# Fewer waits on TensorE, loops of twelve steps in place of four, and next places loaded in mid step: a four-layer graph network on one core

## Chip, core and metric

One core of a Trainium2 chip runs the whole program. The metric is the device time of one execution in microseconds (us). TensorE multiplies matrices, VectorE (DVE in the profile), ScalarE (ACT) and GpSimd (POOL) do the rest, SyncE (SP) issues most DMAs. Each engine has a sequencer that takes its instructions in order, and that also carries out branches, register arithmetic, loads of registers from memory, and waits.

## What is computed

A graph of 2048 nodes with 64 features and 65536 edges sorted by their target goes through four layers, each followed by a residual sum and a layer norm. The reference, cut to what matters here:

```python
x = _layernorm(x + _L0_gnn_ref(...))   # attention by node pairs
x = _layernorm(x + _L1_gnn_ref(...))   # GATv2: edge logits, softmax over each target's edges
x = _layernorm(x + _L2_gnn_ref(...))   # edge network, mean over each target's edges
x = _layernorm(x + _L3_gnn_ref(...))   # mean of neighbours
# L1
m = leaky_relu(xl[src] + xr[dst] + e, 0.2);  logits = einsum('ehc,hc->eh', m, att[0])
alpha = softmax of logits over the edges of one dst
agg = segment_sum(alpha[:, :, None] * xl[src], dst)
# L2
m = relu(concat([hid[src], hid[dst]]) @ W1 + b1) @ W2 + b2
s = segment_sum(m, dst);  out = s / max(cnt, 1)
```

## The kernel before

The edges are cut into 528 tiles of at most 128 edges, each with targets in one block of 128 nodes, and four tiles make a **step**: `NQ` = 132 steps. Three stages run over all 132 steps, and their loops are what the change touches.

- **Stage l1** (420 to 925 us of the span) makes the logits. GpSimd gathers the source rows of three of the four tiles (L476, `adj<-xl_table,idx`, `gather`), and TensorE takes the fourth tile's rows by 48 small matmuls (`take_near`, L543: 16 blocks of nodes, three bf16 parts each) from a matrix of marks `ohS` that VectorE makes (L1258, in four cuts per step). TensorE also takes the target rows with marks `ohT` (`target`, L532) and projects the edge attributes (L707) after a transpose (L700) that ScalarE copies (L940). VectorE adds (L1317, semaphore `l1_z`), and SyncE writes the rows out (`xl_rows<-adj`) for the next stage.
- **Stage l1b** (1002 to 1166 us) sums the weighted rows per target: `sum1b`, L766, four fp32 matmuls per step into the PSUM tensor `acc`, each at a *place* (the column block of the tile's targets). VectorE makes the marks (L1264) and the weighted rows (L1417), ScalarE the weights (L975). There are four buffers of each.
- **Stage l2** (1222 to 1803 us) is the edge network. TensorE's step `step2` does, in this order: 48 matmuls of `near2` for the next step (L543); then for each of four tiles three `target` matmuls of the next step (L532) and the sum of this step (L830, fp32); after the second tile a transpose (L794); at the end the projection `project_near2` (L798), whose semaphore `l2_ga` lets VectorE add (L1457), after which ScalarE applies the relu (L992, L993; semaphore `l2_relu`), for which the sum L830 waits.

The places are numbers in SBUF (`slotB`). `bring_places` (L525) has TensorE's sequencer load four (or eight) of them into registers, by a register operation and a TENSOR_LOAD. `done(eng, name, m)` (L270) makes an engine wait until a semaphore has counted past step `m`.

`steps(eng, body)` writes the first four steps out and then a hardware loop of 32 turns of four steps (L276), on TensorE, VectorE and ScalarE for all three stages and on SyncE for l1b. GpSimd's gathers and SyncE's `batches` have loops of twelve steps of their own, which stay.

Of the kernel before, what the change touches and what calls it, by code (L numbers as in the profile page):

```python
# [17 lines left out]
P = 128  # L18
NB = N // P
G = 4  # L20
# [3 lines left out]
NQ = NPAIR // G  # L24
# [7 lines left out]
HID = 128  # L32
# [6 lines left out]
CUTS = 4  # L39
# [4 lines left out]
SLOTS = 2  # L44
GS = 4
FAR = G - 1
IDW = P + EC
SUMW = C + H1 + 1

# [18 lines left out]
def build(nc, io, out):  # L68
    ctx = ExitStack()
    with ctx:  # L70
# [5 lines left out]
        def S(name):  # L76
            if name not in sems:
                sems[name] = ctx.enter_context(nc.semaphore(name))
            return sems[name]
# [101 lines left out]
        oh = [carve(low, at, [G, P]) for _ in range(SLOTS)]  # L181
        pay = [carve(low, at, [G, HID]) for _ in range(SLOTS)]
# [73 lines left out]
        acc = ps[:, 0:4, :].rearrange("p a b -> p (a b)")  # L256
# [9 lines left out]
        def done(eng, name, m):  # L266

            if isinstance(m, int) and m < 0:
                return
            eng.wait_ge(S(name), m + 1)  # L270

        def steps(eng, body):

            for s in range(GS):
                body(s, s, 0)
            with eng.Fori(1, NQ // GS) as i:  # L276
                for s in range(GS):
                    body(i * GS + s, s, i)

        def first(q):  # L280
            return isinstance(q, int) and q == 0
# [215 lines left out]
        def _(pe):  # L497
# [25 lines left out]
            def bring_places(q, n):  # L523

                _, places = nc.values_load_multi_w_load_instructions(  # L525
                    slotB[0:1, bass.ds(q * G, n * G)], engines=(mybir.EngineType.PE,), min_val=0,
                    max_val=(NB - 1) * P, skip_runtime_bounds_check_because="clipped to the last block in the table")
                return places
# [6 lines left out]

            def take_near(layer, q, s, table, between=None):

                done(pe, f"{layer}_near", q - SLOTS)
                for b in range(NB):
                    if b % (NB // CUTS) == 0:  # L540
                        done(pe, f"{layer}_ohS", CUTS * q + b // (NB // CUTS))
                    for part in range(3):
                        last = pe.matmul(kv[s % SLOTS][:, 0:C], ohS[s % SLOTS][:, b, :],  # L543
                                         table(part, b), start=b == 0 and part == 0,
                                         stop=b == NB - 1 and part == 2, skip_group_check=True)
                    if between:
                        between(b)
                last.then_inc(S(f"{layer}_near_ps"), 1)
# [208 lines left out]
            done(pe, "ex_out", NKB - 1)  # L757
            zero_sums()

            def sum1b(q, s, places):  # L760

                done(pe, "l1b_oh", q)
                done(pe, "l1b_ex", q)
                done(pe, "l1b_pay", q)
                for j in range(G):
                    last = pe.matmul(acc[0:SUMW, bass.ds(places[j], P)], pay1b[s][:, j, 0:SUMW], oh1b[s][:, j, :],  # L766
                                     start=False, stop=True, skip_group_check=True)
                last.then_inc(S("l1b_sum"), 1)

            def step1b(q, s, i):  # L770
                sum1b(q, s, bring_places(q, 1))
            steps(pe, step1b)
            for b in range(NB):
                if b % 4 == 0:
                    wait_next("sumT_made")
# [8 lines left out]
            zero_sums()  # L784

            def near2(q, s):
                if not (isinstance(q, int) and q < SLOTS):
                    done(pe, "l2_nearT", q - SLOTS)
                take_near("l2", q, s, lambda part, b: xs3[:, part, b * C:(b + 1) * C])

            def turn_near2(q, s):
# [6 lines left out]
                pe.matmul(ga[s % SLOTS][:, FAR * HID:G * HID], atT[s % SLOTS][:, :], w1a[:, :], start=False, stop=True,  # L798
                          skip_group_check=True).then_inc(S("l2_ga"), 1)
            wait_next("tables_made")  # L800
            known = {}

            def targets2(q, s, j, places):

                if j == 0:
                    done(pe, "l2_ohT", q)
                    done(pe, "l2_relu", q - SLOTS)
                for part in range(3):
                    target(q, s, j, part, HID, places, tab3, part == 0, part == 2)

# [5 lines left out]
            project_near2(0, 0)  # L816

            def step2(q, s, i):
                if s == 0:
                    both = bring_places(q, 2)  # L820
                    known[0], known[1] = both[0:G], both[G:2 * G]
                else:
                    known[s + 1] = bring_places(q + 1, 1)
                near2(q + 1, (s + 1) % GS)
                for j in range(G):
                    targets2(q + 1, (s + 1) % GS, j, known[s + 1])
                    if j == 0:
                        done(pe, "l2_relu", q)
                        done(pe, "l2_oh", q)
                    last = pe.matmul(acc[:, bass.ds(known[s][j], HID)], oh[s % SLOTS][:, j, :], pay[s % SLOTS][:, j, :],  # L830
                                     start=False, stop=True, skip_group_check=True)
                    if j == 1:
                        turn_near2(q + 1, (s + 1) % GS)
                last.then_inc(S("l2_sum"), 1)
                project_near2(q + 1, (s + 1) % GS)
            steps(pe, step2)
            wait_next("agg_made")
            transpose_nodes(lambda b: rows2[:, b * P:(b + 1) * P], HID, "aggT_ps")
            project(lambda b: acc[:, b * C:(b + 1) * C], aggT2, w2[:, :], C, "proj_ps", "aggT_made")
# [671 lines left out]
```

## Time and profile before

| | |
|---|---|
| median of three runs | 1930.43 us (1925.3 to 1932.55) |
| profiled execution, its own time | 1923.48 us |
| its span | 1921.7 us |
| mean granted TensorE clock | 0.874 of full speed (1.00 in stages l1b and l2) |
| PE busy | 1480.9 us (77%) |
| DVE busy | 1293.2 us (67%) |
| POOL busy | 789.0 us (41%) |

In the profile PE is TensorE's matmuls, PEld its loading of weights (one before each matmul; a fp32 matmul is two passes, each with its own load), and a name with q (PEq, PEldq) is the sequencer. A start is in us from the span's start; a value in brackets is the idle time before the row and what ended it, where `issue` means that nothing that the profile shows was waited for.

### The profile page before, as it was taken

The page shows a single profiled execution, that of the slowest core. Times are in us where ns is not written, and L with a number is a line of the kernel's source. Part 1 is how long each engine was busy: PE and PEld are TensorE (multiplying, and loading weights), DVE is VectorE, ACT ScalarE, POOL GpSimd, SP SyncE. Part 2 cuts the span into 40 slices and gives each one's busy share as a digit, 9 for nine tenths or more (in the row PEclk, how much of TensorE's full clock was granted, in tenths as well). Part 3 has the DMA queues.
Part 4 walks back from the last instruction along what each step waited for, and adds up shares of the span by engine and source line. Part 5 has one row for each costly group of instructions (what it writes and reads, how often), then busy time and mean ns, then how long its engine had stood idle before and what let it go on. Part 6 is the DMA issues. An engine that isn't in the chain of part 4 may idle for free.

```text
span 1921.7 us, 63690 instructions
## 1 busy us (share of the span) xinstructions
PE 1480.9 (77%) x20546; PEld 1145.5 (60%) x20547; DVE 1293.2 (67%) x2789; ACT 392.0 (20%) x1103; POOL 789.0 (41%) x807
## 2 busy tenths in 40 slices
PE   4566669957777777777348884599999999999776
PEld 2344533245666666656336663578888888888623
DVE  7766655277877777778888876656666666666602
ACT  0255530011111111111221111122222222222200
POOL 0000000047777777777100000556666666666100
PEclk8655569978988989999769997799999999999987
DMA  1000024235554554555113330653333333333310
GB/s 32 4 0 0 0 90 179 90 69 107 115 111 111 110 113 108 114 109 113 35 30 102 103 101 22 244 162 83 83 85 84 85 85 84 83 84 83 127 22 11
DMA packets 207697, 162.11 MB, mean 84 GB/s; under 512 B 121634, under 2 KB 192683, under 8 KB 205614
## 3 DMA queue, kind: packets, MB, share of 16 engines
q1 hardware_dynamic: 143437, 78.44, 14.1%
q0 software_dynamic: 25344, 38.98, 10.1%
q10 hardware_dynamic: 38880, 44.25, 8.9%
q8 instruction: 19, 0.31, 0.1%
q14 instruction: 17, 0.13, 0.0%
HBM read 123.73 MB, written 36.87 MB: 84 GB/s over the span
## 4 chain that ended last, share of the span: by engine, by line
PE 51%; DMA 15%; DVE 14%; issue 9%; SPq 6%; POOL 3%; ACT 2%; ACTq 1%; DVEq 0%; POOLq 0%
PE ps L543 11%; PE ps L830 10%; DMA adj<-xl_table,idx 8%; PE ps L766 7%; PE ps L532 5%; SPq L305 5%; DMA xl_rows<-adj 4%; PE ps L656 3%; PE ps L640 3%; PE ps L852 3%; DVE low L1206 3%; PE ps L798 3%; POOL adj L476 3%; PE ps L666 2%; DMA low<-step_ids 1%
## 5 line engine op out<-in xcount | busy, mean ns | idle before, releaser
L476 POOL DMA_INDIRECT adj<-xl_table,idx x396 | 394.8, 997 | 520.7 <-DMA idx<-srcI 400.3
L476 POOL DMA_INDIRECT adj<-a_table,idx x396 | 389.8, 984 | 480.4 <-DMA a_table<-adj 289.4
L543 PEld LDWEIGHTS ps<-low,adj 128*128 128x128 bf16 x12768 | 460.8, 100 | 92.8 <-issue 59.2
L543 PE MATMUL ps<-low,adj 128*128 128x64 bf16 x12768 | 493.4, 197 | 25.2 <-issue 14.9
L1258 DVE TENSOR_TENSOR adj<-low,adj 128x512 bf16<-128x512 f16 x1072 | 423.7, 416 | 19.6 <-DMA low<-step_ids 19.5
L532 PE MATMUL ps<-low 128*128 x3192 | 421.1, 210 | 0.0
L532 PEld LDWEIGHTS ps<-low 128*128 128x128 bf16 x3192 | 293.3, 101 | 5.1
L830 PE MATMUL ps<-low 128*128 128x128 f32 x1056 | 256.1, 324 | 1.5 <-ACT low L993 1.4
L1457 DVE TENSOR_TENSOR low<-ps,adj 128x384 f32<-128x384 f32 x132 | 73.5, 557 | 197.5 <-PE ps L798 197.5
L830 PEld LDWEIGHTS ps<-low 128*128 128x128 f32 x1056 | 158.1, 189 | 26.8 <-issue 2.3
L640 PE MATMUL ps<-low 128*128 128x128 bf16 x768 | 108.9, 295 | 81.1 <-issue 59.5
L1264 DVE TENSOR_TENSOR low<-col_f,dstL 128x512 f32<-128x512 f32 x198 | 135.6, 685 | 26.7 <-PE ps L766 20.2
L1206 DVE TENSOR_TENSOR low<-low 128x2048 bf16<-128x2048 f16 x96 | 112.8, 1225 | 55.4 <-PE ps L640 55.2
L707 PE MATMUL ps<-web,low 64*128 64x256 f32 x266 | 97.8, 449 | 66.0 <-ACT low L940 61.9
L640 PEld LDWEIGHTS ps<-low 128*128 128x128 bf16 x768 | 87.3, 114 | 102.8 <-issue 99.0
L1317 DVE TENSOR_TENSOR low<-ps,adj 128x256 f32<-128x256 f32 x132 | 56.0, 425 | 108.8 <-DMA adj<-xl_table,idx 87.1
L992 ACT ACTIVATE low<-low 128x384 f32<-128x384 f32 x132 | 69.2, 524 | 251.7 <-DVE low L1457 251.7
L907 ACT ACTIVATE adj<-ps (+1 forms) x97 | 99.5, 1026 | 97.9 <-PE ps L640 64.1
L885 ACT ACTIVATE adj<-ps 128x64 f32<-128x64 f32 x132 | 29.5, 223 | 396.2 <-PE ps L543 271.3
L1248 DVE TENSOR_SCALAR low<-low,part_f 128x512 bf16<-128x512 bf16 x268 | 97.1, 362 | 0.1
L707 PEld LDWEIGHTS ps<-web,low 64*128 64x128 f32 x266 | 41.0, 193 | 92.2 <-ACT low L940 85.9
L766 PE MATMUL ps<-low 128*73 128x128 f32 x528 | 73.0, 283 | 18.3 <-ACT adj L975 15.0
(301 smaller groups left out, 1568.3 us busy)
## 6 DMA issues: line engine op xcount, KB each, us to landing
low<-step_ids ACTq DMA_DIRECT2D x270, 160.0 KB
xl_rows<-adj SPq DMA_DIRECT2D x132, 128.0 KB
adj<-xl_rows SPq DMA_DIRECT2D x132, 128.0 KB, 2.1
adjacency<-adj SPq DMA_DIRECT2D x8, 2048.0 KB, 7.5
adj<-adjacency SPq DMA_DIRECT2D x8, 2048.0 KB, 18.7
adj<-in_edge_attr_dram SPq DMA_DIRECT2D x540, 8.0 KB
adj<-xl_table,idx POOLq DMA_INDIRECT x396
adj<-a_table,idx POOLq DMA_INDIRECT x396
```

The source lines that it names most:

```text
L476: pool.indirect_dma_start(dst(r, j), None, table[:, :], bass.IndirectOffsetOnAxis(idx[u][:, r * G + j:r * G + j + 1], 0)) \
L532: return pe.matmul(ga[s % SLOTS][:, j * width:(j + 1) * width], ohT[s % SLOTS][:, j * P:(j + 1) * P], table[:, part, :][:, bass.ds(places[ ...
L543: last = pe.matmul(kv[s % SLOTS][:, 0:C], ohS[s % SLOTS][:, b, :], table(part, b), start=b == 0 and part == 0, stop=b == NB - 1 and part = ...
L640: last = pe.matmul(flat[:, bass.ds(slots[u * STA + r], P)], ohA[u][:, 2 * e, :, j], ohA[u][:, 2 * e + 1, :, j], start=False, stop=True, sk ...
L707: pe.matmul(ga[s % SLOTS][:, 0:G * C], atT[s % SLOTS][:, :], web[:, :, :].rearrange("p j c -> p (j c)"), start=True, stop=False, skip_grou ...
L766: last = pe.matmul(acc[0:SUMW, bass.ds(places[j], P)], pay1b[s][:, j, 0:SUMW], oh1b[s][:, j, :], start=False, stop=True, skip_group_check= ...
L830: last = pe.matmul(acc[:, bass.ds(known[s][j], HID)], oh[s % SLOTS][:, j, :], pay[s % SLOTS][:, j, :], start=False, stop=True, skip_group_ ...
L907: act.activation(rows_of[:, :, 0:PW * W8].rearrange("p i (w n) -> p w i n", n=W8), flat[:, bass.ds(src, PW * P)].rearrange("p (w i n) -> p ...
L1206: v.tensor_tensor(ohA[u], ids[:, :, None, :].to_broadcast([P, 4, P, GA]), kcolA[:, None, :, :].to_broadcast([P, 4, P, GA]), ALU.is_equal) \
L1248: v.tensor_scalar(o, ids, part_f[:, 0:1], None, ALU.is_equal) \
L1258: v.tensor_tensor(ohS[s % SLOTS][:, part, :], ids[:, None, :].to_broadcast([P, NB // CUTS, P]), node16[:, part, :], ALU.is_equal).then_inc ...
L1264: v.tensor_tensor(bufs[s % len(bufs)][:, :, :], col_f[:, None, 0:P].to_broadcast([P, G, P]), dstL[:, bass.ds(q * G, G)][:, :, None].to_bro ...
```

## The change

Four things, all in the order of instructions that are already there.

1. `take_near` loses its three later waits for the marks' cuts: it waits once, for the fourth cut, ahead of the first of the 48 matmuls (l1 and l2). In l2 it also loses the wait for `l2_near`; `near2` loses the wait for `l2_nearT`, and `targets2` the wait for `l2_relu` of two steps before.
2. `steps` writes twelve steps out (`TURN` = 12) and then loops over ten turns of twelve.
3. In l1b the four places of the next step are loaded after the second matmul of this one, and kept in `known`; a turn begins with a load of its own (`know`).
4. In l2 every step loads the next step's places, and a turn begins with two loads of four places in place of one of eight.

```diff
+TURN = 3 * GS
...
-        def steps(eng, body):
-
-            for s in range(GS):
-                body(s, s, 0)
-            with eng.Fori(1, NQ // GS) as i:
-                for s in range(GS):
-                    body(i * GS + s, s, i)
+        def steps(eng, body, begin=None):
+
+            def turn(t):
+                if begin:
+                    begin(t * TURN)
+                for u in range(TURN):
+                    body(t * TURN + u, u % GS, t * (TURN // GS) + u // GS)
+            turn(0)
+            with eng.Fori(1, NQ // TURN) as t:
+                turn(t)
...
             def take_near(layer, q, s, table, between=None):
 
-                done(pe, f"{layer}_near", q - SLOTS)
+                if layer == "l1":
+                    done(pe, "l1_near", q - SLOTS)
+                done(pe, f"{layer}_ohS", CUTS * q + CUTS - 1)
                 for b in range(NB):
-                    if b % (NB // CUTS) == 0:
-                        done(pe, f"{layer}_ohS", CUTS * q + b // (NB // CUTS))
...
+            def know(q):
+
+                known[0] = bring_places(q, 1)
+
+            def step1b(q, s, i):
                 done(pe, "l1b_oh", q)
                 done(pe, "l1b_ex", q)
                 done(pe, "l1b_pay", q)
+                here = known[0]
                 for j in range(G):
...
+                    if j == 1:
+                        known[0] = bring_places(q + 1, 1)
                 last.then_inc(S("l1b_sum"), 1)
...
             def near2(q, s):
-                if not (isinstance(q, int) and q < SLOTS):
-                    done(pe, "l2_nearT", q - SLOTS)
...
                 if j == 0:
                     done(pe, "l2_ohT", q)
-                    done(pe, "l2_relu", q - SLOTS)
...
             def step2(q, s, i):
-                if s == 0:
-                    both = bring_places(q, 2)
-                    known[0], known[1] = both[0:G], both[G:2 * G]
-                else:
-                    known[s + 1] = bring_places(q + 1, 1)
+                here, ahead = known[0], bring_places(q + 1, 1)
+                known[0] = ahead
...
-            steps(pe, step2)
+            steps(pe, step2, know)
```

How the instructions stand on TensorE in stage l2, from the load of the places to the first sum of a step, in the middle of a turn of the program before. ISA is a register operation of the sequencer (a place's address, or a value to wait for), `waits` names the semaphores:

```order
L525 TENSOR_LOAD slotB
L270 REGISTER_ALU [waits l2_near,l2_nearT]
L543 MATMUL ps<-low,adj 128x64 [waits l2_ohS]
L543 MATMUL ps<-low,adj 128x64 x11
L270 REGISTER_ALU
L543 MATMUL ps<-low,adj 128x64 [waits l2_ohS]
L543 MATMUL ps<-low,adj 128x64 x11
...
L270 REGISTER_ALU
L532 ISA [waits l2_relu,l2_ohT]
L532 MATMUL ps<-low 128x128
```

The same place of the changed program, whose lines are two to five further down:

```order
L529 TENSOR_LOAD slotB
L271 REGISTER_ALU
L547 MATMUL ps<-low,adj 128x64 [waits l2_ohS]
L547 MATMUL ps<-low,adj 128x64 x47
L271 REGISTER_ALU
L536 ISA [waits l2_ohT]
L536 MATMUL ps<-low 128x128
```

Three register operations and three waits have gone from within the 48 matmuls, and three further waits (`l2_near`, `l2_nearT`, `l2_relu`) from around them.

In stage l1b TensorE's step stood like this before:

```order
L525 ISA
L525 TENSOR_LOAD slotB
L270 REGISTER_ALU
L766 ISA [waits l1b_pay,l1b_ex,l1b_oh]
L766 MATMUL ps<-low 73x128
L766 ISA
L766 MATMUL ps<-low 73x128
L766 ISA
L766 MATMUL ps<-low 73x128
L766 ISA
L766 MATMUL ps<-low 73x128
```

and stands like this now:

```order
L271 REGISTER_ALU
L776 ISA [waits l1b_pay,l1b_ex,l1b_oh]
L776 MATMUL ps<-low 73x128
L776 ISA
L776 MATMUL ps<-low 73x128
L529 ISA
L529 TENSOR_LOAD slotB
L776 ISA
L776 MATMUL ps<-low 73x128
L776 ISA
L776 MATMUL ps<-low 73x128
```

The same rows are there, and the load has moved from ahead of the four matmuls to between the second and the third. The last step of a turn has no load; the next turn's first rows are a load.

TensorE's program grows from 5,054 instructions (323,456 bytes) to 10,277 (657,728 bytes), and the body of its loop from 592 to 1,734 instructions in l1, from 98 to 290 in l1b, and from 678 (43 KB) to 1,972 (126 KB) in l2, as counted in the two built programs.

## Rows read from the trace of the kernel before

**Rows 1.** The page: busy time of the engines, code transfers, share of the span, instructions.
```profile
PE 1480.9 (77%) x20546; PEld 1145.5 (60%) x20547; DVE 1293.2 (67%) x2789; ACT 392.0 (20%) x1103; POOL 789.0 (41%) x807
...
q8 instruction: 19, 0.31, 0.1%
```

**Rows 2.** Stretches: start:end length, busy (instructions) per engine, clock, DMA share, GB/s.
```profile
1230.00:1250.00 20.00, 15.29 (x224) 13.55 (x222) 6.67 (x16) 3.71 (x13) 11.38 (x12) 0.91 1.01 392
...
420.00:925.00 505.00, 387.32 (x8253) 309.53 (x8253) 399.45 (x1178) 58.91 (x260) 383.27 (x387) 0.93 0.51 111
1002.00:1166.00 164.00, 139.71 (x1032) 110.85 (x1030) 129.35 (x253) 28.93 (x126) 0.00 (x0) 1.00 0.35 99
1273.60:1803.50 529.90, 515.54 (x8733) 455.96 (x8734) 339.39 (x861) 145.42 (x492) 349.87 (x361) 1.00 0.36 83
```

**Rows 3.** Waits in l1, 500 to 900 us: in total, times, longest.
```profile
POOL adj L476 <- issue: 90.9, 298, 0.3
...
PE ps L707 <- ACT low L940: 49.2, 99, 0.8
...
PE ps L700 <- DMA adj<-in_edge_attr_dram: 41.1, 44, 1.5
...
POOL adj L476 <- DMA xl_rows<-adj: 3.4, 11, 0.3
...
POOL adj L476 <- DVE low L1317: 0.6, 2, 0.3
```

**Rows 4.** GpSimd's gathers in l1, 500 to 900 us: count, busy us, mean ns, idle.
```profile
L476 POOL DMA_INDIRECT adj<-xl_table,idx x311 | 306.4, 985 | 94.8 <-issue 90.9 <-DMA xl_rows<-adj 3.4 <-DVE low L1317 0.6
```

**Rows 5.** Timeline of l1b: start, us, engine, line, operation.
```profile
1060.39 0.42 DVE L1417 TENSOR_TENSOR low<-adj 128x256 f32<-128x256 f32 x1
...
1060.99 0.69 DVE L1264 TENSOR_TENSOR low<-col_f,dstL 128x512 f32<-128x512 f32 x1 [0.18 <-PE ps L766]
...
1061.61 0.42 DVE L1417 TENSOR_TENSOR low<-adj 128x256 f32<-128x256 f32 x1
...
1062.16 0.69 DVE L1264 TENSOR_TENSOR adj<-col_f,dstL 128x512 f32<-128x512 f32 x1
...
1063.68 0.86 PEld L766 LDWEIGHTS ps<-low 128*73 128x73 f32 x8 [0.71 <-issue]
...
1064.88 0.86 PEld L766 LDWEIGHTS ps<-low 128*73 128x73 f32 x8 [0.34 <-issue]
...
1066.08 0.86 PEld L766 LDWEIGHTS ps<-adj 128*73 128x73 f32 x8 [0.34 <-issue]
...
1067.24 0.86 PEld L766 LDWEIGHTS ps<-adj 128*73 128x73 f32 x8 [0.30 <-issue]
...
1068.81 0.86 PEld L766 LDWEIGHTS ps<-low 128*73 128x73 f32 x8 [0.71 <-issue]
```

**Rows 6.** TensorE's sequencer by line, all stages: ns least/median/most, first and last start.
```profile
L525 PEldq TENSOR_LOAD <-slotB x398: 330/335/597, 411.6 to 1802.8; - x199
...
L276 PEldq COMPARE_BRANCH x96: 76/208/227, 448.2 to 1807.0; - x96
...
L270 PEldq EVENT_SEMAPHORE  x747: 51/51/51, 93.3 to 1875.3; - x187
```

**Rows 7.** Timeline of l2, two plain steps and a turn's first (1515.11).
```profile
1505.80 0.29 PEld L798 LDWEIGHTS ps<-w1a,low 64*128 64x128 f32 x2
...
1506.21 1.46 PEld L543 LDWEIGHTS ps<-low,adj 128*128 128x128 bf16 x48
...
1506.32 0.56 DVE L1457 TENSOR_TENSOR low<-ps,adj 128x384 f32<-128x384 f32 x1 [1.41 <-PE ps L798]
...
1506.92 0.52 ACT L992 ACTIVATE low<-low 128x384 f32<-128x384 f32 x1 [1.78 <-DVE low L1457]
1507.35 0.26 ACT L993 ACTIVATE low<-ps 128x128 f32<-128x128 f32 x1
...
1507.60 0.19 PEld L532 LDWEIGHTS ps<-low 128*128 128x128 bf16 x3
1507.63 0.33 PE L532 MATMUL ps<-low 128*128 x3
...
1507.92 0.30 PEld L830 LDWEIGHTS ps<-low 128*128 128x128 f32 x2
...
1510.40 1.46 PEld L543 LDWEIGHTS ps<-low,adj 128*128 128x128 bf16 x48
...
1515.11 1.45 PEld L543 LDWEIGHTS ps<-low,adj 128*128 128x128 bf16 x48 [0.65 <-issue]
```

**Rows 8.** DMA issues: operation, count, KB each, median us from issue to landing.
```profile
idx<-srcI SPq DMA_DIRECT2D x66, 8.0 KB, 1.7
```

More of the change, by code:

```diff
@@ L758, in _ @@
             zero_sums()
-            def sum1b(q, s, places):
+            known = {}
+            def know(q):
+                known[0] = bring_places(q, 1)
+            def step1b(q, s, i):
                 done(pe, "l1b_oh", q)
@@ L764, in sum1b @@
                 done(pe, "l1b_pay", q)
+                here = known[0]
                 for j in range(G):
-                    last = pe.matmul(acc[0:SUMW, bass.ds(places[j], P)], pay1b[s][:, j, 0:SUMW], oh1b[s][:, j, :],
+                    last = pe.matmul(acc[0:SUMW, bass.ds(here[j], P)], pay1b[s][:, j, 0:SUMW], oh1b[s][:, j, :],
                                      start=False, stop=True, skip_group_check=True)
+                    if j == 1:
+                        known[0] = bring_places(q + 1, 1)
                 last.then_inc(S("l1b_sum"), 1)
-            def step1b(q, s, i):
-                sum1b(q, s, bring_places(q, 1))
-            steps(pe, step1b)
+            steps(pe, step1b, know)
             for b in range(NB):
@@ L800, in _ @@
             wait_next("tables_made")
-            known = {}
             def targets2(q, s, j, places):
@@ L818, in step2 @@
             def step2(q, s, i):
-                if s == 0:
-                    both = bring_places(q, 2)
-                    known[0], known[1] = both[0:G], both[G:2 * G]
-                else:
-                    known[s + 1] = bring_places(q + 1, 1)
+                here, ahead = known[0], bring_places(q + 1, 1)
+                known[0] = ahead
                 near2(q + 1, (s + 1) % GS)
                 for j in range(G):
-                    targets2(q + 1, (s + 1) % GS, j, known[s + 1])
+                    targets2(q + 1, (s + 1) % GS, j, ahead)
                     if j == 0:
@@ L829, in step2 @@
                         done(pe, "l2_oh", q)
-                    last = pe.matmul(acc[:, bass.ds(known[s][j], HID)], oh[s % SLOTS][:, j, :], pay[s % SLOTS][:, j, :],
+                    last = pe.matmul(acc[:, bass.ds(here[j], HID)], oh[s % SLOTS][:, j, :], pay[s % SLOTS][:, j, :],
                                      start=False, stop=True, skip_group_check=True)
```

## Prediction, made before the changed kernel ran

> **What bounds the kernel now.** I read the page first, then the stretches of the three stages that the edit touches, then in each stage the waits and the timeline. TensorE is busy for 77% of the span [rows 1], but the three stages have three different limits.
>
> In l1 the limit is GpSimd. Between 500 and 900 us it does 311 gathers, 985 ns each, and the idle time ahead of them is 94.8 us, of which 90.9 us is put down to nothing but its own issue and 4.0 us to a DMA or to VectorE [rows 3, 4]. (306.4 + 94.8) / 311 = 1.29 us a gather, and with three gathers to a step that is 3.87 us a step; 132 of them are 511 us, and the stage takes about 505 us [rows 2]. TensorE waits in the same 400 us for ScalarE's copy (49.2 us) and for attributes (41.1 us) [rows 3], about 0.87 us in each of 104 steps: it has time to spare.
>
> In l1b the reader is to see that TensorE's loads of weights come with a gap put down to issue, though VectorE and ScalarE have four buffers: 1.20, 1.20 and 1.16 us from step to step, and 1.57 us where a turn of four ends [rows 5]. The loads themselves take 0.86 us. The gap is the sequencer's, which works in series: a load of places takes 335 ns, a branch 208 ns, a wait 51 ns, and between these it needs some time for each [rows 6]. A turn is 5.13 us, so the branch costs 1.57 - 1.19 = 0.38 us. VectorE waits for TensorE (0.18 us), and where it doesn't wait its period is 1.17 us (1060.99 to 1062.16) [rows 5].
>
> In l2 TensorE is busy for 515.5 of 529.9 us at full clock [rows 2], but a busy array is not one without holes. Steps are 4.19 us apart (1506.21 to 1510.40), and a turn's first is 4.71 us behind the one before it [rows 7]: the branch with its load of eight places (up to 597 ns [rows 6]) costs 0.52 us. 8733 matmuls at 71 a step are 123 steps in 529.9 us, 4.31 us each, which is (3 x 4.18 + 4.71) / 4.
>
> **The change, part by part.**
>
> *The branches.* A loop of 32 turns branches back 31 times, one of ten turns nine times: 22 branches fewer per stage. In l1b each saves 0.38 us: 8.4 us. A turn of twelve begins with one load, as each step did, so nothing comes on top. In l2 31 x 0.52 = 16.1 us go. The nine that stay cost more: two loads of four (2 x 0.335 us, some 0.1 us between them) stand for one of 0.60 us, so 0.52 + 0.17 = 0.7 us each, 6.3 us in all. In l1 GpSimd sets the pace and TensorE's, VectorE's and ScalarE's branches lie beside it: nothing.
>
> The Trainium skill (Advanced Engine Details and Errata, Control Flow Timing) puts a compare-and-branch at about 108 ns; the row has 208 ns, and the row decides. By the rule the 44 branches of l1b and l2 would give 4.4 us less.
>
> *The load of places in mid step (l1b).* The sequencer carries out the same operations per step as before: five register operations, one load, one computed value, one wait with another operation. A step is bound by their sum (1.19 us) and not by the array (0.86 us of loads), so where the load stands changes nothing. Bounds: if the load fell wholly into time that the array needs anyway, 0.33 us less per step down to VectorE's 1.17 us, so 0.02 us gained, 2.6 us in all; if the two matmuls after the load come late, the same again lost. I take nothing.
>
> *The waits.* In l1 TensorE now waits for the fourth cut of marks before the first matmul. Those marks are made in the step before by VectorE, so TensorE starts up to three cuts later than it could; it had 0.87 us to spare per step, and GpSimd is not behind it. Nothing. In l2, per step, two waits and a computed value go from between the last projection and the first of the 48 matmuls, three computed values from within the 48, and one wait behind them. The array runs the 48 without a hole (1506.21 to 1507.60, 29 ns each), so in there nothing is gained at once, but the sequencer gets ahead sooner, and behind them it is late: three matmuls need (0.33 - 0.22) / 2 x 3 = 0.17 us, and L830 starts 0.32 us after them [rows 7]. Ahead of them, L543 starts 0.41 us after L798's first load, whose two passes need some 0.3. So about 0.1 + 0.15 us of holes can close. What comes late next is the relu: L993 ends at 1507.61 and L830 starts at 1507.92. ScalarE starts L992 0.04 us after VectorE's L1457 ends (1506.32 + 0.56 = 1506.88, then 1506.92) [rows 7]; at that rate L830 can move by at most 0.27 us, and the holes allow 0.25. Bounds: 0 and 0.25 us a step. A register operation for L830's place still lies between the wait and the load, some 0.06 us, so I take 0.16 us. Behind L830 the step has the same instructions as before. The first eight steps wait for the DMA engines, which are full there (share 1.01) [rows 2]: 124 steps x 0.16 = 19.8 us.
>
> GpSimd is the floor in l2: its gathers there have the same form, 3.87 us a step. (12 x 4.02 + 0.7) / 12 = 4.08 us stays above it.
>
> *The code.* This is what the edit costs. In the run before, TensorE's code came in 19 transfers of 0.31 MB together, 16 KB each [rows 1], and its program has 323 KB: every piece came about once, and none of the loops, with 31 branches back each, brought its code again. The largest of them is 43 KB, three or four pieces. The new one in l2 is 126 KB, eight pieces or nine by where it begins, and that in l1 111 KB. No row shows a loop of that size. From below it costs nothing. If the first piece has been given up when the branch comes, the sequencer stands still for one transfer: the nearest row is a small DMA, 1.7 us from issue to landing [rows 8], and a piece is twice as long, so I take 2.0 us. From above, all eight pieces one after another while TensorE waits, 8 x 1.7 = 14 us a turn; but pieces in sequence came while TensorE worked, so the low end is the nearer. Nine times 2.0 is 18 us in l2. In l1 the same 2.0 us fall into TensorE's 0.87 us per step of spare time, taken back in three steps, while gathers run four steps ahead: nothing. l1b's loop is 18.6 KB, two pieces.
>
> The Trainium skill (Runtime: NRT & Kernel Launch, Instruction fetch mechanics) says that TensorE's code store takes 128 KiB in blocks of 16 KiB, and that a taken branch to a block no longer there makes the engine wait for its transfer. That the blocks are of 16 KB, the trace agrees; no run here shows the size of the store. By the rule a loop of eight blocks leaves no room for the block fetched ahead, which is the case forecast; were nothing fetched ahead, the time would be that of the first rival.
>
> *The sum.* l2: -19.8 - 16.1 + 6.3 + 18.0 = -11.6. l1b: -8.4. l1: 0. Together -20.0 us. Against the profiled execution's own time that is 1923.5 - 20.0 = 1903.5 us. The runs shown have a median 7 us above it, so I predict 1930.4 - 20.0 = 1910 us.
>
> **Rivals.**
>
> 1. *The loops' code stays where it is.* For: no loop fetched its code twice, and 126 KB in l2 is little more than the code of two others together. Then the 18 us fall away: 1892 us.
>
> 2. *The waits were not what held l2 up.* L830 still waits for relu or marks, or a hole closes in front and opens at L830. For: relu ends 0.31 us before L830, no wide margin. Against: the array's row of L830 begins too late to be explained by that release. Then -20.0 + 19.8: 1930 us, no change.
>
> 3. *The other side: a refetch is dear.* One mechanism: at the branch back in l2 the first piece is not there, and its transfer stands behind gathers and ids (DMA share 0.36). All gains together are 38.0 us without it, so it decides at 38.0 / 9 = 4.2 us a branch; from 5.3 us on the kernel is slower by over 0.5%. If three pieces come in series, 3 x 2.0 = 6 us: -38.0 + 54 = +16, 1946 us. Against: a fetch that is ahead hides all but the first.
>
> 4. *l1b does not move,* since VectorE, with a branch of its own in a loop of 1.17 us steps, takes over at once: 1918 us. Against: 1.17 plus a twelfth of a branch is under TensorE's 1.22.
>
> **How the numbers follow.** Forecast 0.50 (refetch of 1 to 3 us: 1901 to 1919 us); rival 1 0.22; rival 2 0.13; rival 3 0.09; rival 4 0.06. The range leaves out the dear half of rival 3 and little of rival 1: 1888 to 1930 us. A change of under 0.5%, 9.7 us, can't be told from none. Faster: nearly all of the forecast, rivals 1 and 4, less their edges, 0.74. Same: rival 2 and the cheap end of rival 3, 0.18. Slower 0.08.
>
> **What would show it.** Code transfers of TensorE: about 39 if each piece comes once, 39 + 18 or more if loops refetch (two loops, nine branches). l2: plain steps 4.03 us apart; a turn's first later by 0.7 us (no refetch) or 2.7 us, with a gap ahead of L547 put to issue. l1b: eleven steps of 1.19 us and one of 1.57 us. l1: 505 us as before, GpSimd's gathers at 1.29 us. The prediction is wrong if plain steps of l2 stay at 4.19 us, if the gap at its turns is over 4 us, or if l1 grows longer.

## The result, and the profile after

The changed kernel takes 2002.69 us (median of four runs, 2001.48 to 2004.53) against 1927.87 us for the kernel before in the same session: the ratio is 1.040, 95% interval 1.0374 to 1.0426. The forecast was 1910 us, range 1888 to 1930. It was wrong, and by its sign: what rival 3 describes, a first piece of code that is not there at the branch back, is what happened, in l2 and also in l1, where no rival had put it. That its transfer stands behind the gathers is not shown.

The page of the profile after: the span, the busy row, and TensorE's code transfers (transfers, MB, share of 16 engines' span).

```profile
span 2000.3 us, 61675 instructions
PE 1512.3 (76%) x20546; PEld 1180.7 (59%) x20547; DVE 1291.5 (65%) x2789; ACT 390.2 (20%) x1103; POOL 797.4 (40%) x807
q8 instruction: 211, 3.46, 0.7%
```

The matmuls are as many as before [rows 1], but the code came in 211 transfers where it was 19. The program has 40.1 pieces of 16 KB. If each of the 18 branches back in l1 and l2 fetches the whole loop and the piece behind it again, that is 9 x 9 in l1 and 9 x 10 in l2, and 41 + 171 = 212. So it is not the first piece of a turn alone that is fetched again, but every one.

Where the time went is read from each stage's first and last start of one row: the projection of attributes in l1, the sum in l1b, the projection in l2. Columns: count, ns least/median/most, first to last start. For the kernel before:

```profile
L707 PE MATMUL ps<-web,low x266: 376/475/792, 412.0 to 921.4; 64*128 64x256 f32 x133
L798 PE MATMUL ps<-w1a,low x266: 271/323/374, 1226.7 to 1807.5; 64*128 64x128 f32 x133
```

The same two for the changed kernel:

```profile
L711 PE MATMUL ps<-web,low x266: 376/480/792, 410.3 to 974.8; 64*128 64x256 f32 x133
L805 PE MATMUL ps<-w1a,low x266: 272/322/373, 1269.2 to 1887.8; 64*128 64x128 f32 x133
```

l1 took 509.4 us and takes 564.5 (+55.1); l2 took 580.8 and takes 618.6 (+37.8). By the same reading l1b went from 168.2 to 158.0 (-10.2). Together that is +82.7 us; the two profiled spans differ by 78.6, so some 4 us come back outside the three stages. The sequencer says why. TensorE's branches back, over the whole program and then for stretches of l1, l1b and l2 (count, ns least/median/most):

```profile
L281 PEldq COMPARE_BRANCH  x30: 76/3926/4856, 510.3 to 1887.3; - x30
L281 PEldq COMPARE_BRANCH  x8: 3846/4398/4757, 510.3 to 871.2; - x8
L281 PEldq COMPARE_BRANCH  x9: 207/208/231, 1075.3 to 1192.2; - x9
L281 PEldq COMPARE_BRANCH  x10: 83/4098/4856, 1381.2 to 1887.3; - x10
```

A branch took 208 ns [rows 6]. In l1b it still does; in l1 and l2 it takes some 4 us (the least, 83 ns, is l2's last one, which is not taken). What stands behind one in l2 is seen in the timeline (start, us, row, idle time before it):

```profile
1442.48 2.58 PEld L547 LDWEIGHTS ps<-low,adj 128*128 128x128 bf16 x48 [4.53 <-issue]
...
1447.70 1.46 PEld L547 LDWEIGHTS ps<-low,adj 128*128 128x128 bf16 x48
1447.81 0.56 DVE L1459 TENSOR_TENSOR low<-ps,adj 128x384 f32<-128x384 f32 x1 [6.68 <-PE ps L805]
...
1449.12 1.00 POOL L480 DMA_INDIRECT adj<-a_table,idx  x1 [5.67 <-DVE low L1459]
```

The array stands for 4.53 us, where a turn's first had 0.65 [rows 7]. Then the 48 loads of weights take 2.58 us, where they take 1.46. The clock goes with that: the stretch behind the branch, and the one behind it (columns as in [rows 2], the clock behind the POOL column):

```profile
1441.90:1445.30 3.40, 2.82 (x51) 2.82 (x52) 0.00 (x0) 0.00 (x0) 1.24 (x2) 0.50 0.20 47
1445.30:1452.00 6.70, 6.70 (x100) 5.96 (x98) 2.83 (x8) 1.68 (x6) 2.27 (x3) 1.00 0.13 39
```

After 4.53 us of standing the granted clock is 0.50, the lower of the two levels (1.2 GHz), for 3.4 us, and then 2.4 GHz again. Behind other branches of this stage it stays there for 6.8 us. VectorE and GpSimd wait 6.68 and 5.67 us for TensorE in turn.

In l1 the stall is seen in the waits of 500 to 900 us (in total, times, longest). VectorE's wait for ScalarE, which takes over the rows that TensorE's 48 matmuls make, was this in the kernel before:

```profile
DVE low L1317 <- ACT adj L885: 14.1, 10, 2.2
```

and is the first of these rows now; GpSimd's gathers of the same stretch follow:

```profile
DVE low L1319 <- ACT adj L887: 111.4, 56, 7.2
...
PE ps L711 <- issue: 38.8, 13, 5.0
...
POOL adj L480 <- DMA xl_rows<-adj: 30.3, 34, 4.9
```

```profile
L480 POOL DMA_INDIRECT adj<-xl_table,idx x281 | 279.8, 996 | 120.7 <-issue 79.5 <-DMA xl_rows<-adj 30.3 <-DVE low L1319 10.9
```

GpSimd did 311 gathers there and waited 3.4 us for SyncE's writes [rows 3, 4]; now it does 281, and waits 30.3 us for them, up to 4.9 us at once. TensorE's stall reaches GpSimd, which sets the stage's pace, through ScalarE's copy, VectorE's addition and SyncE's writes, which free the buffers. The granted clock of these 400 us is 0.87, where it was 0.92.

### The profile page after: what moved, and what is told of

It reads as the page before. It is cut to its first block, busy times and chain, and to the rows that moved or that the text cites. A ratio compares the mean times of both kernels' runs of the same rounds, so it can differ in the third digit from the quotient of the medians.

```text
span 2000.3 us, 61675 instructions
## 1 busy us (share of the span) xinstructions
PE 1512.3 (76%) x20546; PEld 1180.7 (59%) x20547; DVE 1291.5 (65%) x2789; ACT 390.2 (20%) x1103; POOL 797.4 (40%) x807
## 4 chain that ended last, share of the span: by engine, by line
PE 57%; DVE 14%; issue 10%; SPq 9%; DMA 5%; ACT 2%; ACTq 1%; DVEq 0%; POOL 0%; POOLq 0%
PE ps L547 15%; PE ps L832 9%; SPq L309 8%; PE ps L776 7%; PE ps L536 6%; PE ps L660 3%; PE ps L854 3%; PE ps L644 3%; DVE low L1208 3%; PE ps L805 3%; DMA adj<-in_edge_attr_dram 2%; PE ps L711 2%; PE ps L670 2%; DMA low<-step_ids 1%; SPq L379 1%
## 5 line engine op out<-in xcount | busy, mean ns | idle before, releaser
L480 POOL DMA_INDIRECT adj<-xl_table,idx x396 | 400.7, 1012 | 562.3 <-DMA idx<-srcI 398.8
L547 PE MATMUL ps<-low,adj 128*128 128x64 bf16 x12768 | 523.9, 201 | 58.8 <-issue 44.7
L547 PEld LDWEIGHTS ps<-low,adj 128*128 128x128 bf16 x12768 | 489.8, 103 | 129.6 <-issue 84.0
L536 PE MATMUL ps<-low 128*128 x3192 | 438.3, 213 | 0.0
L536 PEld LDWEIGHTS ps<-low 128*128 128x128 bf16 x3192 | 302.4, 103 | 8.6
L711 PE MATMUL ps<-web,low 64*128 64x256 f32 x266 | 105.0, 479 | 93.4 <-ACT low L942 45.4
L644 PEld LDWEIGHTS ps<-low 128*128 128x128 bf16 x768 | 87.2, 114 | 102.8 <-issue 98.5
L776 PE MATMUL ps<-low 128*73 128x128 f32 x528 | 78.7, 285 | 10.0 <-ACT adj L977 4.3
```

The source lines that it names most:

```text
L480: pool.indirect_dma_start(dst(r, j), None, table[:, :], bass.IndirectOffsetOnAxis(idx[u][:, r * G + j:r * G + j + 1], 0)) \
L536: return pe.matmul(ga[s % SLOTS][:, j * width:(j + 1) * width], ohT[s % SLOTS][:, j * P:(j + 1) * P], table[:, part, :][:, bass.ds(places[ ...
L644: last = pe.matmul(flat[:, bass.ds(slots[u * STA + r], P)], ohA[u][:, 2 * e, :, j], ohA[u][:, 2 * e + 1, :, j], start=False, stop=True, sk ...
L711: pe.matmul(ga[s % SLOTS][:, 0:G * C], atT[s % SLOTS][:, :], web[:, :, :].rearrange("p j c -> p (j c)"), start=True, stop=False, skip_grou ...
L776: last = pe.matmul(acc[0:SUMW, bass.ds(here[j], P)], pay1b[s][:, j, 0:SUMW], oh1b[s][:, j, :], start=False, stop=True, skip_group_check=True)
```

## The experiments

Eleven kernels ran. Most are the changed kernel with another number of steps written out (`head`) and another turn (`turn_of`) on one engine or stage:

```diff
-        def steps(eng, body, begin=None):
+        def steps(eng, body, begin=None, head=TURN, turn_of=TURN):
 
-            def turn(t):
+            def turn(base, n, i):
...
-            turn(0)
-            with eng.Fori(1, NQ // TURN) as t:
-                turn(t)
+            turn(0, head, 0)
+            if head == NQ:
+                return
+            with eng.Fori(0, (NQ - head) // turn_of) as t:
+                turn(t * turn_of + head, turn_of, t * (turn_of // GS) + head // GS)
```

The theory after the result: **(A)** a loop that does not fit into the store of code, together with the piece fetched ahead, is fetched anew at each branch back, and the branch waits. Against it: the other engines' longer loops do it; or it is the length in instructions; or **(C)** each fetch holds the running code up. The results, with stages read as above, in us; the kernel before was 1924.6, 1924.6 and 1925.6 us in the three sessions:

| run | median | ratio, 95% | l1 | l1b | l2 | code transfers |
|---|---|---|---|---|---|---|
| before | | 1 | 509.4 | 168.2 | 580.8 | 19 |
| changed | 2002.7 | 1.037 to 1.043 | 564.5 | 158.0 | 618.6 | 211 |
| e1, all loops at four | 1915.8 | 0.995 to 0.998 | 507.3 | 168.5 | 571.2 | 19 |
| e2, turns of eight | 1901.0 | 0.987 to 0.991 | 510.4 | 161.7 | 563.5 | 24 |
| e3, l1b at twelve, rest four | 1906.0 | 0.990 to 0.994 | 507.7 | 158.0 | 573.5 | 21 |
| e4, TensorE at four, others twelve | 1916.7 | 0.995 to 0.999 | 517.1 | 168.5 | 570.8 | 19 |
| e5, e3 and TensorE's l1 at twelve | 1959.0 | 1.014 to 1.021 | 566.8 | 158.0 | 573.0 | 111 |
| e6, e5 moved by 132 instructions | 1922.6 | 0.996 to 1.000 | 520.3 | 158.2 | 578.9 | 66 |
| e7, e3 and TensorE's l2 at twelve | 1953.5 | 1.011 to 1.017 | 510.9 | 157.9 | 619.8 | 121 |
| e8, e3 and TensorE's l2 with no loop | 1889.2 | 0.977 to 0.984 | 511.5 | 157.9 | 555.4 | 99 |
| e9, before, waits alone | 1905.3 | 0.987 to 0.991 | 507.0 | 168.2 | 564.4 | 19 |
| e10, no loop in l1b and l2 | 1862.8 | 0.964 to 0.969 | 513.5 | 131.5 | 553.9 | 108 |
| e11, e10 and no loop in l1 | 1877.6 | 0.968 to 0.977 | 534.8 | 131.2 | 554.6 | 176 |

**e1: all loops back to four steps,** so waits and mid-step loads stay (`head=4, turn_of=4` everywhere).

> The changed kernel with all loops at four steps again (four written out, 32 turns of four); the waits stay gone, the load in mid step and the two loads at a turn's start stay. Theory A (a loop of TensorE that is longer than its code store fetches its code again in every turn, and its branch back waits for that): nothing is fetched twice, about 19 code transfers, TensorE's branches 0.2 us again, l1 509 us, plain steps of l2 4.05 to 4.15 us, l2 turns a little dearer (two loads): 1910 to 1925 us. Theory B (the front wait for marks and the two loads hold the kernel up, not the code): over 1960 us.

Everything that was lost is back, so neither the waits nor the loads lost it. l1b is where it was before, with a load in mid step in three steps of four: it gives nothing there. In l2 a turn's first stands out more, though. Its 48 loads start 4.81 us after the step before, where [rows 7] had 4.71 over plain steps of 4.19:

```profile
1485.59 1.46 PEld L547 LDWEIGHTS ps<-low,adj 128*128 128x128 bf16 x48
1490.40 1.46 PEld L547 LDWEIGHTS ps<-low,adj 128*128 128x128 bf16 x48 [0.86 <-issue]
1494.44 1.45 PEld L547 LDWEIGHTS ps<-low,adj 128*128 128x128 bf16 x48
```

**e2: turns of eight** (`head=4, turn_of=8` everywhere). TensorE's loop has 1,158 instructions in l1, and 1,316 in l2, lying across six pieces of 256.

> As e1_loops4, with four steps written out and then 16 turns of eight in every loop. TensorE's body is 1,158 instructions in l1 and 1,316 (84 KB, six pieces of 16 KB touched) in l2. Theory A with a store of eight pieces, one of them fetched ahead: 24 or 25 code transfers, no long branch, half of e1's branches: 1897 to 1910 us. Theory A with a store of six pieces or less: l2 fetches its pieces again in each of 16 turns, over 110 transfers and 15 branches of 4 us, over 1990 us.

All branches are short (15 of them in l2, the last not taken):

```profile
L281 PEldq COMPARE_BRANCH  x15: 76/208/208, 1318.7 to 1786.3; - x15
```

A loop of six pieces stays, and fewer turns pay: 7.7 us in l2 and 6.8 in l1b against e1.

**e3: l1b alone at twelve** (`head=12, turn_of=12` in l1b on all engines, four elsewhere).

> As e1_loops4, but the loops of l1b alone (on all engines) at twelve steps written out and ten turns of twelve; TensorE's body there is 290 instructions, two pieces. Theory A: l1b 157 us in place of 167, the rest as e1: 10 us less than e1, 1900 to 1915 us. Theory B says the same of this stage but stays over 1950 us.

The ten microseconds of l1b are real and come alone.

**e4: TensorE at four, all the other engines at twelve.**

> TensorE's loops at four steps, those of VectorE, ScalarE and SyncE at twelve as in the changed kernel. Theory A: it is TensorE's code alone, so as e1_loops4 within 5 us. Rival C (the longer loops of the other engines fetch again too, or their written-out steps start late): in between, 1940 to 2000 us, with more transfers in the other engines' queue than 21.

No loss, 1916.7 us for e1's 1915.8, with ten executions of each: it is TensorE's code alone. (l1 is 10 us longer in the profiled execution; in the other runs with TensorE's loop of four it takes 507 to 514 us. Why it is longer in this one stays open.)

**e5: as e3, with TensorE's l1 at twelve** (`steps(pe, step1, head=12, turn_of=12)`), 1,735 instructions across eight pieces.

> l1b turns once in 12 steps, and so does TensorE in l1; everything else turns once in four. TensorE's loop of l1 has 1,735 instructions and lies across 8 pieces of 256. Theory A (what a turn costs is the fetching of all its pieces again after a branch back, because the loop and the piece fetched ahead of it don't fit): nine branches of 3.7 to 4.9 us instead of 0.2, two slow steps behind each, l1 560 to 565 us, so about 50 to 55 us above the 1906 of the run with l1b alone: 1952 to 1965, and around 100 transfers of TensorE's instructions instead of 21. Rival B (it needs the other engines' loops of twelve steps too, or the long code ahead): l1 stays near 507 us and the time near 1906.

As A said, 53 us above e3; l1 with 566.8 us lies just over its 560 to 565. The transfers add up too: e3's 21, nine for the longer program, and nine for each of nine misses make 111.

**e6: the same loop, 132 instructions further on,** across seven pieces in place of eight. The matmuls that move it write to a bank that nothing reads.

```diff
+            for _ in range(66):
+                pe.matmul(ps[:, 7, 0:C], zeros[0:1, 0:P], zeros[0:1, 0:C], start=True, stop=True, skip_group_check=True)
             wait_next("tables_made")
```

> As the run before it, with 66 small matmuls (132 instructions) of TensorE ahead of the loops, written into an unused bank while it waits for the tables. They do no work for the result; they shift the same 1,735 instructions of l1's loop so that they lie across 7 pieces of 256 instead of 8. Theory A1 (eight pieces are kept, the one fetched ahead among them): the whole loop stays, branches of about 0.2 us, about 30 transfers, 1900 to 1911 us. Theory A2 (fewer are kept, or it is the length in instructions that counts): branches of 4 to 5 us as in the run before, 1952 to 1965 us, about 100 transfers.

Neither case came out whole. TensorE's branches in l1, 500 to 900 us, in e5:

```profile
L281 PEldq COMPARE_BRANCH  x8: 3516/4326/5180, 509.9 to 878.3; - x8
```

and in e6 (all nine, then those of 560 to 610 us and of 645 to 710):

```profile
L283 PEldq COMPARE_BRANCH  x9: 215/222/5021, 511.7 to 887.0; - x9
L283 PEldq COMPARE_BRANCH  x2: 215/216/218, 563.9 to 607.3; - x2
L283 PEldq COMPARE_BRANCH  x2: 222/2494/4766, 652.3 to 704.0; - x2
```

Five branches are short and four long, and the transfers agree: 21 + 9 + 4 x 9 = 66. With the same number of instructions, where the loop lies changes nine misses in nine into four in nine, so its length is not all that counts. A loop over six pieces stays (e2, which is also shorter), one over seven is on the edge, and those over eight and nine never stay. One shift was tried. The Trainium skill (Runtime: NRT & Kernel Launch, Instruction fetch mechanics) gives the store 128 KiB, eight blocks of 16 KiB: seven and the one fetched ahead are exactly that, and the runs put the edge there.

The rows also give TensorE's own pace in l1, where it is behind and catches up. The turn after a late one takes 607.3 - 563.9 = 43.4 us; after a long branch a turn takes 704.0 - 652.3 = 51.7 and 563.9 - 511.7 = 52.2. A miss thus costs 8.6 us. The kernel before takes 46.5 us for twelve steps, from its own branches:

```profile
L276 PEldq COMPARE_BRANCH  x26: 207/208/215, 506.4 to 893.6; - x26
```

(387.2 / 25 x 3). So TensorE wins back about 3.1 us a turn: 9 x (8.6 - 3.1) = 50 us, where e5 lost 53.

**e7: as e3, with TensorE's l2 at twelve.**

> l1b turns once in 12 steps, and so does TensorE in l2; everything else once in four. The loop of l2 has 1,972 instructions across 9 pieces. Theory A: nine branches of 4 to 5 us, each with a first step of 10 to 11 us instead of 4.8, l2 about 618 us instead of 573: 1946 to 1955 us, about 100 transfers of TensorE's instructions; l1 stays at 507. Rival B: l2 stays near 573 and the time near 1906.

As A said: 47.5 us above e3, and l2 takes 619.8 us for its 618. The transfers are 21 + 10 + 9 x 10 = 121. The first step is shorter than A's 10 to 11 us. A branch in the timeline, with plain steps around it:

```profile
1496.16 1.46 PEld L547 LDWEIGHTS ps<-low,adj 128*128 128x128 bf16 x48
1504.83 2.59 PEld L547 LDWEIGHTS ps<-low,adj 128*128 128x128 bf16 x48 [4.58 <-issue]
1511.34 1.46 PEld L547 LDWEIGHTS ps<-low,adj 128*128 128x128 bf16 x48
1515.46 1.46 PEld L547 LDWEIGHTS ps<-low,adj 128*128 128x128 bf16 x48
1519.57 1.46 PEld L547 LDWEIGHTS ps<-low,adj 128*128 128x128 bf16 x48
```

The clock behind it (columns as in [rows 2]), and the code transfers from this branch to the next, 1499.7 to 1556.7 us:

```profile
1503.80:1510.60 6.80, 5.76 (x68) 5.54 (x69) 0.00 (x0) 0.49 (x2) 1.40 (x2) 0.50 0.14 30
q8 instruction: 10, 0.16, 1.2%
```

Against e1's 4.81 and 4.05 us, the first interval is 3.9 us longer and the second, most of it at half the clock, 2.5 us. Over the nine branches, and against e3, which has the same loops but this one, it is 4.2 us in the first interval and 1.65 in the second on average, since the clock is low for 3.4 us behind some branches and 6.8 behind others. The ten plain steps of a turn average 4.16 us, in e3 4.08 (in e1 4.05).

The trace's own times of the ten transfers say what a branch waits for. They come one after another over the whole turn, as the code reaches them. Only one falls into the branch: it starts 1.1 to 2.5 us after the branch does and takes 0.9 to 1.4 us, and the branch ends 1.4 to 1.5 us after it has landed. So TensorE waits for one piece, and for some four times as long as a transfer takes. (In the branches of l1 in e5 one or two transfers fall.)

e5 and e7 together put 53.0 + 47.5 us on e3's 1906.0, which makes 2006.5; the changed kernel takes 2002.7.

**e8: as e3, with TensorE's l2 written out** (`head=132`), with no branch in the stage.

> TensorE's l2 is written out over all its steps, with no loop and no branch at all; l1b turns once in 12, l1 once in four. About 99 pieces are fetched, nearly as many as in the changed kernel. Theory A (what costs is the branch to a piece that isn't there, since it has to be waited for, and not the fetching as such): no step is long, plain steps of 4.06 to 4.15 us throughout, l2 540 to 550 us against 573, 1875 to 1888 us. Rival C (each fetched piece costs the running code time, some 0.4 us or more): l2 stays at 573 us or above and the time at 1905 or more.

99 pieces come, and no step is long. Steps of the 48 loads:

```profile
1499.81 1.46 PEld L549 LDWEIGHTS ps<-low,adj 128*128 128x128 bf16 x48
1503.86 1.46 PEld L549 LDWEIGHTS ps<-low,adj 128*128 128x128 bf16 x48
1508.03 1.46 PEld L549 LDWEIGHTS ps<-low,adj 128*128 128x128 bf16 x48
1512.07 1.46 PEld L549 LDWEIGHTS ps<-low,adj 128*128 128x128 bf16 x48
```

So rival C falls for l2: what costs is the branch to a piece that isn't there. A fetch beside running code costs little or nothing. Steps average 4.11 us here, where the plain ones of e3 and e1 average 4.08 and 4.05, and none behind the stage's start is over 4.4. Code without a loop also has less for the sequencer to work out (e10), so the two are not told apart. The stage is 5 us longer than expected, and the time 1 us; steps of 4.17 us and more between those of 4.05 make it so.

**e9: the kernel before, with the removed waits alone.** (Edit 1 of the change; loops and loads of places as before.)

> The kernel before with the removed waits alone; its loops turn once in four steps and it loads places as before. Theory A (the waits are worth 0.12 us a step of l2, and the second load of places at a turn's start costs 0.2 us a turn): plain steps of l2 of 4.06 us, a turn's first 4.6, l2 563 to 567 us, and 6 to 7 us less than the run with all loops at four steps: 1906 to 1911 us. Rival D (the second load costs nothing, and the slower first step there has another cause): the same time as that run, 1913 to 1918 us.

At 1905.3 us it is a little under A's 1906 to 1911. The waits are worth 16.4 us in l2; l1 is 2.4 us shorter, which is within its scatter (507 to 514 us in runs with the same loop). A turn of l2:

```profile
1490.28 1.46 PEld L543 LDWEIGHTS ps<-low,adj 128*128 128x128 bf16 x48 [0.54 <-issue]
1494.35 1.46 PEld L543 LDWEIGHTS ps<-low,adj 128*128 128x128 bf16 x48
1498.41 1.46 PEld L543 LDWEIGHTS ps<-low,adj 128*128 128x128 bf16 x48
1502.50 1.46 PEld L543 LDWEIGHTS ps<-low,adj 128*128 128x128 bf16 x48
1507.01 1.45 PEld L543 LDWEIGHTS ps<-low,adj 128*128 128x128 bf16 x48 [0.55 <-issue]
```

Plain steps 4.07 us apart in place of 4.19; the turn takes 16.73 us, in e1 16.95. The second load costs 0.3 us at a turn's first (4.51 against 4.81): with turns of four, edit 4 of the change loses 7 us in l2 (564.4 against 571.2).

**e10: TensorE with no loop in l1b and l2,** the other engines at twelve there, l1 at four.

> TensorE's l1b and l2 are written out without a loop, its l1 turns once in four; VectorE, ScalarE and SyncE turn once in 12 in l1b and l2. Against the run with l2 alone written out (1889): ten seams of 0.35 us fewer in l1b (3.5 us), and every fourth step of l2, which was 0.19 us longer when VectorE and ScalarE branch there, as short as the others in two cases of three (22 x 0.19 = 4.2 us): 1879 to 1885 us, about 110 transfers. If the longer fourth step has nothing to do with VectorE's branch: 1884 to 1888.

This is the fastest, 3.3% under the kernel before, and 16 us under the low end of what was expected. l2 moved by 1.5 us only, so the steps of 4.17 us aren't VectorE's branch; their cause stays open. What was not foreseen is l1b, 26.4 us shorter than in e8. TensorE's sequencer in l1b from 1060 to 1120 us, in e3:

```profile
L271 PEldq ALU_OP  x49: 32/32/36, 1060.8 to 1119.3; - x49
L271 PEldq EVENT_SEMAPHORE  x49: 51/51/51, 1060.9 to 1119.4; - x49
L529 PEldq TENSOR_LOAD <-slotB x50: 330/334/351, 1060.2 to 1119.9; - x50
L529 PEldq FUSED_REGOPS  x46: 51/51/51, 1060.1 to 1119.7; - x46
```

and the same 60 us of e10:

```profile
L271 PEldq EVENT_SEMAPHORE  x61: 51/51/51, 1060.1 to 1119.4; - x61
L531 PEldq TENSOR_LOAD <-slotB x61: 329/330/337, 1060.4 to 1119.7; - x61
```

Written out, the step's number is a constant. The register operation that works out what to wait for, and the one for the place's address, are gone from every step. That makes 61 steps in the 60 us instead of 50, 0.98 us a step. VectorE keeps up, from one making of marks to the next 0.94 us:

```profile
1062.69 0.68 DVE L1268 TENSOR_TENSOR low<-col_f,dstL 128x512 f32<-128x512 f32 x1
...
1063.63 0.68 DVE L1268 TENSOR_TENSOR adj<-col_f,dstL 128x512 f32<-128x512 f32 x1
```

**e11: l1 written out too.**

> As the run before it, with TensorE's l1 written out as well. About 88 more pieces come in l1. Theory A (a fetch costs nothing without a branch, and GpSimd sets l1's pace): l1 505 to 508 us, the time within 3 us of the run before it. Rival C (pieces fetched in l1 stand behind GpSimd's gathers or hold TensorE up, and GpSimd has no pace to win back): l1 over 512 us and the time 5 us or more above it.

Here rival C's numbers come: l1 is 21 us longer in the profiled execution, which is the slowest of four, and the median 15 us, over executions that lie further apart than any others (1864.5 to 1886.4). 68 more pieces came, not 88. TensorE's and the other engines' work from 500 to 900 us (columns as in [rows 2]), in e10:

```profile
500.00:900.00 400.00, 303.63 (x6468) 242.51 (x6464) 314.78 (x922) 46.77 (x206) 306.40 (x308) 0.93 0.49 110
```

and in e11:

```profile
500.00:900.00 400.00, 308.26 (x6162) 248.39 (x6158) 298.96 (x882) 43.95 (x196) 287.05 (x293) 0.86 0.48 107
```

The granted clock is 0.86 in place of 0.93, and TensorE's matmuls take 50.0 ns each in place of 46.9: 6162 x 3.1 ns is 19 us of these 400. That is where its time goes; GpSimd does 293 gathers in place of 308. Why the clock is lower, whether it is the fetches, and by what they would do it, stays open: no experiment separates it. TensorE's longest wait for attributes is 2.8 us, in e10 1.4.

## Why the prediction was wrong

- **The code: the step that failed.** The forecast took 2.0 us a branch in l2, one piece fetched while TensorE waits, as "pieces in sequence came while TensorE worked". One piece is what the branch waits for, and the others do come while TensorE works (e7). The price was wrong. e7 loses 46.3 us in l2 against e3 though it saves 22 of e1's seams of 0.76 us, so a miss costs (46.3 + 16.7) / 9 = 7.0 us. The branch itself takes 3.5 to 4.6 us more than it did, about twice the 2.0: the transfer starts late, and the code runs on only 1.4 us after it has landed. Two things behind it weren't in the sum at all. The clock is at half for 3.4 or 6.8 us, some 1.65 us, and every piece of the loop comes again, in steps that are 0.08 us longer, 0.8 us a turn. The upper bound of 14 us a turn held it, but the choice of the low end put 18 us where 63 belong, and rival 3, whose turning point of 4.2 us is well under 7.0, at 0.09.
- **l1: the second failed step.** The forecast put nothing here: a miss would fall into TensorE's waits of 0.87 us per step, "taken back in three steps", with gathers four steps ahead. e6 measures what is won back: 3.1 us in a turn of twelve, 0.26 us a step. Waiting for ScalarE's copy is part of a chain that TensorE itself starts, and a late TensorE waits for it just as long: 38.8 us in 81 waits in e5, 49.2 us in 99 before [rows 3]. And a miss costs 8.6 us there, not 2.0. So 5.5 to 6.6 us of each miss reach the stage's end, 55 us in place of nothing. That is the larger part of the error (l2's code is 45 us), and no rival had named it.
- **The signs.** The prediction named three that would show it wrong. Plain steps of l2 left 4.19 us, but the gap at l2's turns is over 4 us and l1 grew longer.
- **The waits: right in kind.** 4.19 to 4.07 us a step in l2, where 0.16 was taken off: 16.4 us for 19.8. Rival 2 is out, and so is rival 1, as the code did not stay.
- **The branches and loads in l2: right.** The seam with two loads is 0.76 us (0.7 forecast); 31 x 0.52 less 9 x 0.76 is 9.3 us for 9.8. With these, l2 is -16.4 - 9.3 + 63.0 = +37.3 us, and +37.8 was measured.
- **l1b: nearly right.** -10.2 us for -8.4, and nothing from the mid-step load (e1); rival 4 is out. But the floor of 1.17 us that was read for VectorE [rows 5] was TensorE's pace seen through the buffers: in e10 it is 0.94.
- **The transfers:** 39 + 18 = 57 stood for loops that fetch their first piece again. The count was 211: all pieces come again, which "or more" allowed and no term of the sum held.

## What to carry to other kernels

Before a loop body on TensorE is made longer, count the 16 KB pieces that it touches where it will lie: a loop over six stayed here, one over seven was lost in some turns, and those over eight and nine in every turn, at 6 to 7 us a turn of the stage's time. Either stay under that or leave the loop out altogether, which paid in l2 (18 us against e3) and in l1b, but cost about 15 us in l1. Written-out code also frees the sequencer from working out what it waits for. In l1b, where the sequencer is the limit, leaving the loop out was worth 26.4 us, and fewer branches 10.2. And spare time is not the sum of an engine's waits: ask whether what it waits for would still be as late if the engine itself came later.

## What was not expected of the hardware

- A taken branch of TensorE to code that is no longer there takes 3.5 to 5.2 us (e5, 500 to 900 us), in place of 0.21, though the piece that it waits for takes 0.9 to 1.4 us to transfer (e7).
- The code transfers of a miss cover the whole loop: 9 and 10 pieces a turn in e5 and e7. In e6 misses and hits follow each other, four and five of nine; why the loop stays after some misses and not after others stays open.
- An array that has stood for 4.5 us resumes at the lower clock, and stays there for 3.4 us (the changed kernel) or 6.8 (e7).
- Code that runs straight on is fetched at a cost of at most 0.06 us a step in l2 (e8: 4.11 us against e1's 4.05). In l1 written-out code came with a lower clock, 0.86 for 0.93 (e11), and a longer stage; why stays open.
